# Eight heads' exponentials moved to the end of ScalarE's slot, and the dense output tail laid among the first local slots

**Profile.** The page is one execution under the profiler, slowest core; times in us unless marked ns, Lnnn a source line. Parts: engine busy times, 40 slices in busy tenths (PEclk is TensorE's granted clock), DMA queues, the critical chain, the costliest instruction groups (busy, mean ns, idle before and its releaser), DMA issues.

```text
span 1858.1 us, 48906 instructions
## 1 busy us (share of the span) xinstructions
PE 1728.7 (93%) x19903; PEld 998.0 (54%) x19904; DVE 1705.3 (92%) x1778; ACT 1324.6 (71%) x2364; POOL 1205.3 (65%) x893
## 2 busy tenths in 40 slices
PE   8999997588999999999999999999999999999987
PEld 3233322355656566565566565665665656555664
DVE  7788976899999999999999999999999999999975
ACT  0465665577788778777887788778877877777753
POOL 3011114799787767877777777778777787777751
PEclk8699999799999999999999999999999999999999
DMA  5111111000111000110011010101100110001000
GB/s 165 56 57 55 54 34 41 7 11 16 27 33 41 16 14 26 47 41 14 13 28 47 12 43 16 28 12 48 42 16 9 31 47 17 9 17 28 14 12 25
DMA packets 61559, 58.87 MB, mean 32 GB/s; under 512 B 12912, under 2 KB 52016, under 8 KB 61344
## 3 DMA queue, kind: packets, MB, share of 16 engines
q1 hardware_dynamic: 61344, 55.83, 10.6%
HBM read 32.80 MB, written 4.39 MB: 20 GB/s over the span
## 4 chain that ended last, share of the span: by engine, by line
PE 51%; DVE 36%; issue 8%; ACT 3%; DMA 1%; SPq 0%; DVEq 0%; POOL 0%; POOLq 0%; ACTq 0%
PE ps_o L1203 8%; PE ps_g L1147 7%; PE ps_g L1191 7%; DVE rot L1568 7%; DVE ss L1546 6%; PE ps_s L1178 5%; DVE rcos L1554 4%; PE ps_g L1235 4%; DVE ss_max L1524 3%; PE ps_g L1156 3%; PE ps_s L367 3%; PE ps_f L1249 3%; DVE PT L1540 3%; DVE den L1532 3%; PE ps_o L384 3%
## 5 line engine op out<-in xcount | busy, mean ns | idle before, releaser
L1027 POOL TENSOR_TENSOR rsin<-qk,scaled_tab 128x1024 f32<-128x1024 f32 x192 | 455.5, 2394 | 25.6 <-issue 25.6
L1147 PE MATMUL ps_g<-wqk,xs 128*128 128x512 f32 x768 | 403.4, 608 | 11.1 <-ACT qk L1370 5.4
L1203 PE MATMUL ps_o<-zT,M 128*128 128x256 f32 x1504 | 341.3, 380 | 0.0
L1415 ACT COPY zT<-ps_g 128x512 f32<-128x512 f32 x384 | 196.5, 597 | 198.9 <-PE ps_g L1191 198.9
L1203 PEld LDWEIGHTS ps_o<-zT,M 128*128 128x128 f32 x1504 | 284.1, 190 | 68.3 <-issue 33.3
L1156 PEld LDWEIGHTS ps_g<-ident,rot 128*128 128x128 f32 x1536 | 191.0, 142 | 231.0 <-issue 146.4
L1051 POOL TENSOR_TENSOR Pl<-Pl,rden_l 128x1024 f32<-128x1024 f32 x96 | 184.5, 1922 | 175.3 <-DVE rcos L1561 153.3
L1370 ACT COPY qk<-ps_g 128x512 f32<-128x512 f32 x376 | 223.2, 594 | 68.0 <-PE ps_g L1147 56.4
L1156 PE MATMUL ps_g<-ident,rot 128*128 128x128 f32 x1536 | 232.0, 275 | 26.5 <-ACT xnT L1428 24.4
L1554 DVE TENSOR_TENSOR rcos<-qk,scaled_tab 128x2048 f32<-128x2048 f32 x96 | 225.8, 2352 | 10.2 <-DVE rot L1568 0.5
L1561 DVE TENSOR_TENSOR rcos<-rcos,rsin 128x2048 f32<-128x2048 f32 x96 | 221.8, 2310 | 9.9
(11 more groups left out here) (158 smaller groups left out, 2735.7 us busy)
## 6 DMA issues: line engine op xcount, KB each, us to landing
wqk<-in_wqk SPq DMA_DIRECT2D x24, 256.0 KB, 4.2
xs<-xF SPq DMA_DIRECT2D x168, 32.0 KB, 1.9
Q<-q_parts SPq DMA_DIRECT2D x48, 96.0 KB
K<-k_parts SPq DMA_DIRECT2D x48, 96.0 KB
xw<-xw SPq DMA_DIRECT2D x96, 48.0 KB, 1.9
wvT<-in_wvT SPq DMA_DIRECT2D x6, 512.0 KB, 4.3
wo<-in_wo SPq DMA_DIRECT2D x6, 512.0 KB, 5.5
scaled_tab<-in_tab SPq DMA_DIRECT2D x24, 128.0 KB
```

What stands on the lines that cost most here:

```text
L1027: nc.gpsimd.tensor_tensor(r4[:, :, :, e, :], n4[:, :, :, 1 - e, :], sin[:, :, :, e, :].broadcast_to([128, 2, H, DH // 2]), ALU.mult).then_ ...
L1147: nc.tensor.matmul(bank_g("qk", T, j)[:], xs[:, it % 2, W + 128 * t:W + 128 * t + 128], wqk[:, S * j:S * j + S], start=True, stop=True).th ...
L1203: last = nc.tensor.matmul(ps_o[:, 0:256], M[(it // B) % 2][:, h, :], zT[:, h, 256 * half:256 * half + 256], start=h == 0, stop=h == H - 1)
L1415: nc.scalar.copy(zT[:, :, q0:q0 + W], full_g("z", T, w)[:].rearrange("p (h q) -> p h q", h=H)).then_inc(g_free, 1)
```

**Old kernel.**

- median of three runs: 1868.07 us (1862.57 to 1873.32)
- profiled execution's own time: 1859.9 us
- its span: 1858.1 us
- TensorE, matmul: 1728.7 us busy, 93%
- VectorE: 1705.3 us busy, 92%
- ScalarE: 1324.6 us busy, 71%
- GpSimd: 1205.3 us busy, 65%
- chain that ended last: TensorE 51%, VectorE 36%, issue 8%, ScalarE 3%

**Task.**

```python
# x: (4, 512, 128), float32
x = _layernorm(x + dense_attention(x))         # 16 heads of 8, softmax over all 512 keys, then @ Wo
x = _layernorm(x + local_layers(x))

def local_layers(x):                           # DEPTH 6, HEADS 16, DIM_HEAD 64, WINDOW 32
    for i in range(DEPTH):
        x = attn_layer(shift_tokens(x), ...) + x
        x = ffn_layer(shift_tokens(x), ...) + x      # layer norm, gated gelu, 341 inner
    return x

def attn_layer(x, Wqkv, qs, ksc, Wo):
    q, k, v = jnp.split(x @ Wqkv, 3, -1)             # 1024 wide each
    q = l2norm(q) * qs
    k = l2norm(k) * ksc
    q = q * cos * scale + rotate_half(q) * sin * scale
    k = k * cos * inv + rotate_half(k) * sin * inv
    # each window of 32 queries sees its own 32 keys and the 32 before
    sim = einsum('bhwie,bhwje->bhwij', bq, bk2) * 8.0
    attn = softmax(where(mask, -max, sim), -1)
    return einsum('bhwij,bhwje->bhwie', attn, bv2) @ Wo
```

**Patch.** The local attention splits the 16 heads. For the lower eight VectorE subtracts the maximum and ScalarE takes one exponential of all eight, which VectorE sums, as before. For the upper eight ScalarE reads the scores from PSUM itself, in eight instructions of 64 columns with the negated maximum as bias and the sum as a second output; they stand behind the squares at the end of ScalarE's slot, and the seeding of the next tile's scores stands behind them. The inverse of the sums moves to the head of VectorE's next slot. The factor 8 moves into the rotary tables. In the last turn of the dense part, the first local projections come one group earlier, VectorE takes the first two tiles' squares itself and brings tile 0 up to its rotated q and k there, and the dense output's transposition, projection, layer norm and last transposition are laid among the local slots -2 to 4. Left out of the diff below are semaphores, waits and lists of functions.

```diff
@@ -295,15 +297,18 @@
                     nc.gpsimd.tensor_copy(V[:, :, :, 0:HD], v_next[:]).then_inc(s_v, 1)
                 if isinstance(b, int) and b == B:
                     local.first_tables()
-                    pool.wait_ge(a_full, A_SCORED)
+                    pool.wait_ge(a_full, A_LOWER)
                     local.slot(-3)
+                    local.slot(-2)
                     local.clear_rest()
-                    local.slot(-2)
                 if old:
+                    if not cur:
+                        for T in range(-1, 3):
+                            local.slot(T)
                     pool.wait_ge(s_var, b)
                     nc.gpsimd.tensor_tensor(rstd[:], mv[:, :, 1], keep.half[:, 0:NT], ALU.pow).then_inc(s_rstd, 1)
                     if not cur:
-                        local.slot(-1)
+                        local.slot(3)
                     pool.wait_ge(s_y, NT * b)
                     pool.sem_inc(s_waited, 1)
                     nc.gpsimd.tensor_copy(keep.x1[:, bass.ds((b - 1) * NT, NT), :], y[:]).then_inc(s_x1, 1)
...
@@ -474,14 +487,20 @@
                     if values:
                         transpose_values(bv, gv)
                 if isinstance(b, int) and b == B:
-                    output_copied = transpose_output()
                     local.slot(-2)
-                    project_output(output_copied, bank_m(), m_full)
                     local.slot(-1)
-                if old:
+                    pe.wait_ge(a_free, ua.now() + 2)
+                    local.slot(0)
+                    transpose_last(o_t)
+                    local.slot(1)
+                    pe.wait_ge(s_last_oT, 1)
+                    project_output(None, bank_m(), m_full)
+                    for T in range(2, 5):
+                        local.slot(T)
+                    pe.wait_ge(s_y, NT * B)
+                    transpose_last(y)
+                elif old:
                     transpose_y(b - 1)
-                if isinstance(b, int) and b == B:
-                    pe.wait_ge(a_free, ua.now() + 2)
 
             turns(pe, body, [ud, ua, um])
 
...
@@ -527,15 +546,18 @@
                                 take_x()
                             if (g, j) == (0, 2):
                                 take_latents()
-                        if old and (g, j) == (3, 1):
-                            if not cur:
-                                local.first_guess(0)
-                                local.squares(1)
+                        if old and cur and (g, j) == (3, 1):
                             nc.scalar.copy(oT[:], full()[:]).then_inc(a_free, 1)
                 if isinstance(b, int) and b == B:
-                    local.slot(-2)
-                    local.slot(-1)
-                if old:
+                    for T in range(-2, 1):
+                        local.slot(T)
+                    act.wait_ge(s_lastT, 1)
+                    nc.scalar.copy(oT[:], ps_m[:]).then_inc(s_last_oT, 1)
+                    for T in range(1, 5):
+                        local.slot(T)
+                    act.wait_ge(s_lastT, 2)
+                    nc.scalar.copy(keep.xF[:, (B - 1) * S:B * S], ps_m[:]).then_inc(s_xF, 1)
+                elif old:
                     nc.scalar.copy(keep.xF[:, bass.ds((b - 1) * S, S)], full()[:]).then_inc(a_free, 1)
                     act.wait_ge(a_free, ua.now() + 2)
                     act.sem_inc(s_xF, 1)
...
@@ -662,13 +684,19 @@
                         if isinstance(b, int) and b == B:
                             if (g, j) == (0, 3):
                                 local.constants()
-                            if g in (1, 2) and j % 2:
-                                local.take_qk(g - 1, j // 2)
-                            if (g, j) == (2, 0):
+                            if (g, j) in ((1, 0), (2, 0)):
+                                local.squares(g - 1)
+                                local.norms(g - 1)
+                            if g < 2 and j % 2:
+                                local.take_qk(g, j // 2)
+                            if (g, j) == (1, 4):
+                                dve.wait_ge(a_full, A_LOWER)
+                                local.times_cos(0)
+                            if (g, j) == (2, 2):
+                                local.add_sin(0)
+                            if (g, j) == (2, 4):
                                 dve.wait_ge(a_full, A_SCORED)
-                                local.times_cos(0)
-                            if (g, j) == (2, 6):
-                                local.norms(0)
+                                local.times_norms(0)
                         if j == 2 and split:
                             split_negmax(bm, gm)
                         if new and old:
...
@@ -677,20 +705,22 @@
                         if new:
                             if (g, j) == (3, 7):
                                 take_v(b + 1)
-                        if old:
+                        if old and cur:
                             if (g, j) == (3, 3):
-                                if not cur:
-                                    local.add_sin(0)
-                                    local.slot(-2)
-                                residual(b - 1, full if cur else full_m, d_free if cur else m_free)
+                                residual(b - 1, full, d_free)
                             if (g, j) == (3, 4):
                                 mean_and_variance(b - 1)
                             if (g, j) == (3, 6):
-                                if not cur:
-                                    local.slot(-1)
                                 normalise(b - 1)
                     if values:
                         divide(gv)
+                if isinstance(b, int) and b == B:
+                    for T in range(-2, 3):
+                        local.slot(T)
+                    residual(B - 1, full_m, m_free)
+                    mean_and_variance(B - 1)
+                    local.slot(3)
+                    normalise(B - 1)
 
             turns(dve, body, [ud, um, chain])
 
...
@@ -809,8 +839,9 @@
         xnT = early.place("xnT", [128, S])
         early.at = shared.at + 4 * 2 * NT * S * 4
         rcos = early.place("rcos", [128, 2 * H, DH])
+        rot = [early.place("rot0", [128, 2 * H, DH])]
         rsin = early.place("rsin", [128, 2 * H, DH])
-        rot = early.place("rot", [128, 2, 2 * H, DH])
+        rot.append(early.place("rot1", [128, 2 * H, DH]))
         qT = early.place("qT", [128, HP, 2, 128])
         qk = early.place("qk", [128, 2, 2 * H, DH])
         sq = early.place("sq", [128, 2 * H, DH])
...
@@ -1400,14 +1437,22 @@
 
             def seed_scores(T):
                 act.wait_ge(sub_done, T)
+                act.wait_ge(exp_done, 9 * T)
                 src = mask[:, 0 if T % NT == 0 else 1]
                 for e in range(2):
                     last = nc.scalar.copy(ps_s[:, e], src)
                 last.then_inc(seeded, 1)
 
-            def exps(T):
+            def lower_exps(T):
                 act.wait_ge(sub_done, T + 1)
-                nc.scalar.activation(P[:, T % 2], P[:, T % 2], ACT.Exp, scale=QK_SCALE).then_inc(exp_done, 1)
+                nc.scalar.activation(P[:, T % 2, 0:8, :], P[:, T % 2, 0:8, :], ACT.Exp).then_inc(exp_done, 1)
+
+            def upper_exps(T):
+                if T >= 2:
+                    act.wait_ge(rden_done, T - 1)
+                for h in range(8, 16):
+                    nc.scalar.activation(P[:, T % 2, h, :], ps_s[:, 1, h - 8, :], ACT.Exp, bias=neg_max[:, T % 2, h:h + 1],
+                                         accum_out=den[:, T % 2, h:h + 1]).then_inc(exp_done, 1)
 
             def take_z(T, w):
                 _, t = tile_at(T)
...
@@ -1442,13 +1487,11 @@
                         take_qkT(T + 1, j)
                     if j == 1:
                         if is_tile(T):
-                            exps(T)
+                            lower_exps(T)
                         if gates is not None:
                             take_xnT(gates)
                 if is_tile(T):
                     take_x(T)
-                if is_tile(T) and is_tile(T + 1):
-                    seed_scores(T + 1)
                 if gates is not None:
                     for k in range(3):
                         gate(gates, k)
...
@@ -1459,6 +1502,10 @@
                     first_guess(T + 3)
                 if is_tile(T + AHEAD):
                     squares(T + AHEAD)
+                if is_tile(T):
+                    upper_exps(T)
+                if is_tile(T) and is_tile(T + 1):
+                    seed_scores(T + 1)
                 if is_tile(T - 1):
                     for w in range(4):
                         take_z(T - 1, w)
...
@@ -1521,17 +1568,24 @@
             def maxima(T):
                 s = ps_s[:].rearrange("p e j k -> p (e j) k")
                 dve.wait_ge(s_full, T + 1)
```

(82 more changed lines are left out.)

**Outcome.** Slower: a run takes 6.0% more time than it did.

The median is 1979.85 us (1977.75 to 1981.83) against 1868.16 us before: the ratio is 1.0598, 95% interval 1.0566 to 1.0631. The kernel became 112 us slower. The profiled span grew by 120.2 us, from 1858.1 to 1978.3 us.

The account below looks back on a forecast made before the run. VectorE was taken to bound the local part, TensorE close behind; 1868 us plus 74 in the local slots minus 19 from dense tail and rotary work gave 1923, taken as 1905 us, range 1850 to 1945.

Parts of the forecast that it names:

- the ring: Next tile's scores wait for ScalarE's copies, guess, squares, exponentials and seeding: about 14.5 us without gates, 20.5 with gates.
- The step that failed: Four local slots: 57.4 us of VectorE's work, 7.2 idle with gates, 0.7 in another slot, 65.3 against 62.1.
- The head: Before the local slots: dense tail returns VectorE's 4.9 us of idle, rotary work moved to dense part some 14, about 19 less.
- the sum of 1923: Whole kernel: 1868 us before, plus 74 over 23 rounds of four local slots, minus 19 from dense tail and rotary work.
- ScalarE's ends may pack closer: End of ScalarE's slots: work may pack closer than added up, so 1905 us was taken instead of 1923.
- The strongest rival: Local slots: ScalarE's slack absorbs added work, VectorE's saving counts until TensorE binds at 0.6 us a slot; about 1800 us; faster 0.22.

**Why the prediction was wrong in size and right in direction.**

The forecast was 1905 us with a range up to 1945, slower with a chance of 0.68; the kernel took 1979.85 us.

**The main cause is the place of the new work in ScalarE's fixed order.** The eight exponentials, and the seeding of the next tile's scores behind them, stand at the end of ScalarE's slot, behind copies, gates, guess and squares. TensorE can't begin the next scores before the seeding, and VectorE can't take the maxima before the scores. With the same instructions moved ahead of gates, guess and squares, the kernel took 1852.1 us, 128 us less, and was 14 us faster than the kernel before. The prediction named this ring, and in the slot with gates, where it saw the ring exposed, it was right in size: from scores to scores TensorE was forecast to take 20.5 us instead of 18.9 and took 19.9 instead of 18.2 in the mean; from maxima to maxima the slot took 20.2 us against 15.2 before. In the slots without gates it put the ring at about 14.5 us; in the slot with the layer norm, where TensorE also waited for the seeding, 14.95 was measured. The Trainium skill says that the queues of ScalarE and VectorE are strictly first in, first out ("PSUM — Partial Sum Buffer", section "Engine vs sequencer instructions"); the trace agrees, with the seeding at 1021.41 us right behind the last exponential of 1021.09.

**The step that failed is VectorE's idle time outside the slot with gates.** The prediction added up four slots as VectorE's work, 57.4 us, its idle time in the slot with gates, 7.2 us, and 0.7 us in one of the three others: 65.3 us against 62.1. Measured were 68.06 against 62.37. VectorE's work came to 57.0 us and its idle time in the slot with gates to 6.0 us, both near the forecast, but its idle time in the three others to 5.1 us instead of 0.7: 1.7 in the slot with values, 2.6 in the slot with output and 0.8 in the slot with the layer norm. Two causes were left out:

- *The slot with values* took 16.48 us instead of 15.99. The cause is TensorE's clock. Of the 20 slots with gates between tiles 12 and 90, 18 have a granted clock of 0.5, the 1.2 GHz of its two levels, in the scores or values behind the wait for the seeding; between the first and the last maxima it was at 0.5 for 172 us, for 24 us in the kernel before. The scores behind the wait took 1.73 us in the mean of 17 of the 20 slots instead of 1.5, and the two passes for values, at the head of the slot with values, 1.93 us instead of 1.12. With three matmuls that nobody reads, 0.90 us each, put into the wait, both ran at the full clock (1.47 and 1.12 us), the slot with values took 15.25 us and the kernel 1945.5 us. The sum had priced the wait and forgotten what follows it. The Trainium skill tells of a matmul kernel that waits for DMA again and again and starts each next burst at the halved clock ("TensorE: Matmul & The Clock Gate", section "HAM oscillation — how this bites in real kernels"). The trace agrees for the wait for ScalarE here, in 18 of 20 slots, and with the wait filled it was so in none.
- *The slot with output* took 16.42 us instead of 15.57. There VectorE waits 2.3 us for the feed-forward's output matmul (43.1 us over 19 slots; 7.2 us over 21 before). With the halved subtraction and sum, and the inverse moved out, VectorE comes to the output 1.3 us sooner after its maxima (0.53, 0.52 and 0.25 us). The matmul ends 0.7 us later behind the maxima than before (8.20 us instead of 7.51), as the scores are now ready only 0.05 us ahead of the maxima instead of 0.57. So the saving turns into a wait. With the exponentials and the seeding moved forward the kernel has the same wait (46.3 us over 21) and a slot of 16.2 us, so this part is no effect of the late seeding: a faster VectorE meets it anyway.

**A smaller part of the loss has no named cause.** In some slots TensorE also stopped for 0.9 to 2.5 us, mostly inside the scores (three of the 20 slots with gates, the ones left out of the 17 above), and the trace shows nothing that released it. Between the first and the last maxima this came to 18.3 us, to 4.8 us in the kernel before and to 5.2 us with the exponentials and the seeding moved forward. It goes with the late seeding and may be worth up to 13 us; what it is stays open.

**The head was overrated.** Forecast was 19 us less. The first maxima came 11.45 us earlier; VectorE meets new waits there (2.21 us for the sine products, 2.53 us for squares), which are most of the missing 7.6 us. With the dense output tail alone laid among the local slots, and the heads not split, the first maxima came 12.6 us earlier, but the kernel took 1861.4 us, about 5 us less than before. In its trace six slots with gates ran in part at the halved clock, 1.7 us longer each, against two before; why they did stays open.

**The last step, from the sum of 1923 down to 1905 us, had no row behind it.** "ScalarE's ends may pack closer" was a hope; the measured 19.9 and 14.95 us lie near the 20.5 and 14.5 us of the sum. With it the range ended at 1945 and missed. The real sum of the local slots is 5.69 us times about 23, 131 us, less 11 us at the head.

**The strongest rival, 1800 us by VectorE's saving, is far off even with the order mended.** VectorE's two halved instructions did save 1.05 us a slot (1.22 to 0.69 us and 1.18 to 0.66 us), a little less than the 1.2 us of the forecast. With the exponentials early the kernel took 1852.1 us, only 9 us below the 1861.4 us of the dense tail alone. The gain went into waits of VectorE for TensorE: 46.3 us for the output matmul and 37.8 us for scores in 1350 us. In the kernel before, TensorE was busy for 286.4 of 300 us beside VectorE's 291.1, so there was little below VectorE's time to fall to.

**What to carry to other kernels.**

Before adding work to an engine that is 71% busy, follow the order of its instructions to the one that others wait for, slot kind by slot kind: here, against the 1861.4 us of the dense tail alone, the same eight exponentials cost 118 us behind the squares and gave 9 us ahead of the gates. Price a new wait of TensorE together with the slower clock of what comes behind it. And where a bound engine is made faster, look for the waits that its lateness was hiding; the next engine, at 95% busy, takes most of the gain.

**What was not expected of the hardware.**

- Adding 22 times 2.8 us of matmuls whose result nobody reads made the kernel 34 us faster (1979.9 to 1945.5 us), as TensorE's clock was back at its full level for the scores and the values behind the wait.
- An exponential of 64 columns with a bias from memory and a sum as second output is two instructions in the record, 0.32 us and 0.21 us by the means, and a pair starts every 0.29 us: eight pairs take 2.5 us, where one instruction over the 512 columns of the lower heads takes 0.65 us.
- GpSimd's waits for the inverse sums are the longest of the changed kernel (259.9 us of 1350), and with the exponentials forward they shrink to 3.4 us. They follow the late exponentials; no run here removed them alone, so their own share in the loss is not known.
